# Second expert weights converted inside the first expert steps, GpSimd out of the conversions

### What is the reference?

```python
x = x + xattn(layernorm(x), ctx, ctx, mask, wq, wk, wv, gamma, beta, dense_w, dense_b)
def ffn(x, gate_w, w1, w2):                    # called on layernorm(x)
    top_v, top_i = jax.lax.top_k(jnp.einsum('bsd,ed->bse', x, gate_w), 2)
    gates = jax.nn.softmax(top_v, axis=-1)
    combine = jnp.sum(jax.nn.one_hot(top_i, 8) * gates[..., None], axis=-2)
    out = jnp.zeros_like(x)
    for e in range(8):
        h = jax.nn.relu(jnp.einsum('bsd,fd->bsf', x, w1[e]))
        out = out + combine[..., e, None] * jnp.einsum('bsf,df->bsd', h, w2[e])
    return out
x = x + ffn(layernorm(x), gate_w, w1, w2)
```

### What was edited?

Of the second-layer units only the first two (`EARLY`) are converted in the output pass. The other six are converted by ScalarE and VectorE at the end of expert steps 0 to 5, and TensorE's step j waits for unit max(j+1, 2) instead of for all eight; each expert gets at least one tile, so that step j never needs an expert above j. The loops of the expert steps have six written-out steps ahead of the hardware loop instead of two. GpSimd does no conversion any more: VectorE makes the remaining part of both halves in the query pass, and the two units of the plan are gone from it. Their sums of squares stay, with another scratch place. TensorE gets 40, 20 and 12 extra matmuls of 128x512 (`keep_busy`) during the plan.

```diff
+WARM = (40, 20, 12)
-        SPLIT = 2 * (2 * E - 2)
+        EARLY = 2
         def pass4(eng, step):
-            for j in range(2):
-                step(j, j)
-            with eng.Fori(1, (ST - 5) // 2) as i:
+            for j in range(E - EARLY):
+                step(j, j % 2)
+            with eng.Fori((E - EARLY) // 2, (ST - 5) // 2) as i:
...
             for k in range(TOPK * NT):
                 if k % NT == 0:
+                    keep_busy(bank[2], WARM[k // NT])
                     pe.wait_ge(spread_done, k // NT + 1)
...
             last.then_inc(slots_done, 1)
+            keep_busy(bank[2], WARM[TOPK])
...
                 wait(pe, y_done, j - 1)
+                if j < E:
+                    pe.wait_ge(wlo_done, 2 * (E + max(j + 1, EARLY)))
                 for f in range(FC):
...
-            pe.wait_ge(wlo_done, SPLIT + 2)
...
-            def leading(k, half, count, scaled=False):
+            def leading(k, half, count):
                 a, b = half * HALF, (half + 1) * HALF
-                if scaled:
-                    plain(act, (scaled_done, (count + 1) // 2))
-                    nc.scalar.copy(split(k)[0][:, a:b], unit(k)[:, a:b]).then_inc(whi_done, 1)
-                else:
-                    plain(act, (wlo_done, count - half))
-                    nc.scalar.activation(split(k)[0][:, a:b], unit(k)[:, a:b], ACT.Copy,
-                                         scale=w_scale[:, col(k)]).then_inc(whi_done, 1)
+                plain(act, (wlo_done, count - half))
+                nc.scalar.activation(split(k)[0][:, a:b], unit(k)[:, a:b], ACT.Copy,
+                                     scale=w_scale[:, col(k)]).then_inc(whi_done, 1)
...
-                if live(i, 2 * E - 4):
+                if live(i, 2 * EARLY):
                     leading2(E + (i - half) // 2, half, 2 * E + i)
...
-            act.wait_ge(wlo_done, SPLIT)
             for e in (E - 2, E - 1):
-                sum_squares(E + e, E + e + 1, w2_in[e], 16, w_sb[:, 2 * E - 2])
+                sum_squares(E + e, E + e + 1, w2_in[e], 16, x_sb[:, NT // 2:].rearrange("p t d -> p (t d)"))
             roots(2 * E - 2, 2 * E, 3)
             act.wait_ge(scale_done, 3)
-            for i, k in enumerate((2 * E - 2, 2 * E - 1)):
-                nc.scalar.activation(unit(k), unit(k), ACT.Copy, scale=w_scale[:, k:k + 1]).then_inc(scaled_done, 1)
-                act.wait_ge(scaled_done, E + i + 1)
-                act.wait_ge(wlo_done, SPLIT + i)
-                nc.scalar.copy(split2(k, 0, UNIT)[0], raw2(k, 0, UNIT)).then_inc(whi_done, 1)
...
                 if live(j - 1, ST):
                     gated(j - 1, 1 - par)
+                if isinstance(j, int) and j < E - EARLY:
+                    for half in range(2):
+                        leading2(E + EARLY + j, half, 2 * (E + EARLY + j) + half)
...
-                    raw = unit(i // 2)[:, HALF:]
-                    nc.gpsimd.tensor_tensor(raw, raw, w_scale[:, col(i // 2)].to_broadcast([P, HALF]), ALU.mult).then_inc(scaled_done, 1)
...
-                    nc.gpsimd.tensor_tensor(lo[:, HALF:], unit(k)[:, HALF:], hi[:, HALF:], ALU.subtract).then_inc(wlo_done, 1)
...
-            for i, k in enumerate((2 * E - 2, 2 * E - 1)):
-                pool.wait_ge(whi_done, SPLIT + i + 1)
-                hi, lo = split2(k, 0, UNIT)
-                nc.gpsimd.tensor_tensor(lo, raw2(k, 0, UNIT), hi, ALU.subtract).then_inc(wlo_done, 1)
...
-                if half == 0 and live(i, 2 * E):
-                    rest((i - half) // 2, 0, HALF, i)
+                if live(i, 2 * E):
+                    rest((i - half) // 2, half * HALF, (half + 1) * HALF, i)
...
-                if live(i, 2 * E - 4):
+                if live(i, 2 * EARLY):
                     rest2(E + (i - half) // 2, half * HALF, (half + 1) * HALF, 2 * E + i)
...
+            chain(ts(tiles_of[:, :], tiles_of[:, :], 1.0, None, ALU.max))
...
                 if live(j + 2, ST):
                     rows_out(j + 2, par)
+                if isinstance(j, int) and j < E - EARLY:
+                    for half in range(2):
+                        rest2(E + EARLY + j, half * HALF, (half + 1) * HALF, 2 * (E + EARLY + j) + half)
```

More of the change, by code:

```diff
@@ L768, in step2 @@
                 if live(i, 2 * E):
-                    leading((i - half) // 2, half, i, scaled=half == 1)
+                    leading((i - half) // 2, half, i)
             pass23(act, step2, LAG2)
@@ L877, in step2 @@
                     nc.gpsimd.tensor_tensor(row, row, beta_sb[:, :], ALU.add).then_inc(xb_done, 1)
-                i, half = t - CONV2 + 1, (u - CONV2 + 1) % 2
-                if isinstance(i, int) and i == 0:
-                    pool.wait_ge(scale_done, 1)
-                if half == 0 and live(i, 2 * E):
-                    raw = unit(i // 2)[:, HALF:]
-                    nc.gpsimd.tensor_tensor(raw, raw, w_scale[:, col(i // 2)].to_broadcast([P, HALF]), ALU.mult).then_inc(scaled_done, 1)
[L885 to L890, removed]
-                    nc.gpsimd.tensor_tensor(lo[:, HALF:], unit(k)[:, HALF:], hi[:, HALF:], ALU.subtract).then_inc(wlo_done, 1)
             pass23(pool, step2, LAG2)
```

### Where does the old version spend its time?

How to read it: one execution, slowest core, us unless ns; L and a number is a source line. 1 busy time by engine, 2 the same in 40 slices (tenths; PEclk the granted TensorE clock), 3 DMA queues, 4 the chain that set the end, 5 groups by cost and what they waited for, 6 DMA issues and landing times. The chain is left out here.

```text
span 506.4 us, 11357 instructions
## 1 busy us (share of the span) xinstructions
PE 393.5 (78%) x3348; PEld 279.7 (55%) x3348; DVE 284.6 (56%) x826; ACT 213.1 (42%) x421; POOL 229.2 (45%) x281
## 2 busy tenths in 40 slices
PE   6776457765759787681129999999999999999980
PEld 2333234644535454441128777777777777777750
DVE  2899769899825589968963333433334333343330
ACT  0676635666764767646302223222232222322220
POOL 0454629576223436430722555455454555544421
PEclk9999758899878879955558999999999999999995
DMA  6888920011263111440001232322332223332221
GB/s 203 279 266 288 345 109 1 2 41 42 70 220 147 53 63 64 157 145 1 0 21 34 43 53 46 52 43 44 44 53 53 44 43 47 51 53 44 32 27 16
DMA packets 22609, 42.28 MB, mean 84 GB/s; under 512 B 3393, under 2 KB 17090, under 8 KB 21410
## 3 DMA queue, kind: packets, MB, share of 16 engines
q1 hardware_dynamic: 12770, 23.01, 13.6%
q0 software_dynamic: 7488, 10.23, 12.7%
q10 hardware_dynamic: 2304, 8.39, 5.2%
HBM read 29.95 MB, written 9.57 MB: 78 GB/s over the span
## 5 line engine op out<-in xcount | busy, mean ns | idle before, releaser
L1299 DVE SCALAR_TENSOR_TENSOR x_sb<-bank,x_sb 128x512 f16<-128x512 f32 x78 | 54.0, 692 | 143.6 <-ACT x_sb L834 143.6
L626 PE MATMUL bank<-x_sb,w_sb 128*128 128x128 f16 x624 | 124.2, 222 | 0.0
L624 PE MATMUL bank<-x_sb,w_sb 128*128 128x128 f16 x624 | 124.1, 222 | 0.0
L625 PE MATMUL bank<-x_sb,w_sb 128*128 128x128 f16 x624 | 123.6, 221 | 0.0
L834 ACT ACTIVATE x_sb<-bank 128x512 f16<-128x512 f32 x78 | 46.6, 597 | 180.4 <-PE bank L626 180.4
L635 PE MATMUL bank<-w_sb,x_sb 128*128 x312 | 118.8, 382 | 0.1
L942 POOL DMA_INDIRECT out<-x_sb,row_sb x39 | 62.1, 1593 | 59.6 <-DVE x_sb L1309 56.5
L636 PE MATMUL bank<-w_sb,x_sb 128*128 x312 | 85.0, 273 | 0.0
L624 PEld LDWEIGHTS bank<-x_sb,w_sb 128*128 x624 | 61.5, 99 | 41.2 <-issue 7.4
L625 PEld LDWEIGHTS bank<-x_sb,w_sb 128*128 x624 | 61.7, 99 | 3.1
L626 PEld LDWEIGHTS bank<-x_sb,w_sb 128*128 x624 | 61.4, 98 | 1.1
(11 more groups left out here) (170 smaller groups left out, 746.5 us busy)
## 6 DMA issues: line engine op xcount, KB each, us to landing
w_sb<-in_w ACTq DMA_DIRECT2D x16, 512.0 KB, 5.1
w_sb<-in_w SPq DMA_DIRECT2D x8, 1024.0 KB, 6.9
x_sb<-in_ctxT SPq DMA_DIRECT2D x16, 128.0 KB, 4.1
w_sb<-in_xq SPq DMA_DIRECT2D x4, 512.0 KB, 6.1
x_sb<-in_xr SPq DMA_DIRECT2D x1, 2048.0 KB, 10.1
w_sb<-w_sb SPq DMA_DIRECT2D x16, 128.0 KB, 2.4
out<-wkv_sb SPq DMA_DIRECT2D x16, 128.0 KB, 1.7
x_rows<-vgb_sb SPq DMA_DIRECT2D x16, 128.0 KB, 1.8
```

The source lines that it names most:

```text
L624: nc.tensor.matmul(dst, w_hi, g_hi, start=(c == 0), stop=False)
L625: nc.tensor.matmul(dst, w_hi, g_lo, start=False, stop=False)
L626: last = nc.tensor.matmul(dst, w_lo, g_hi, start=False, stop=(c == DC - 1))
L1299: nc.vector.scalar_tensor_tensor(hT_sb[par][:, 1, a:b], hT_ps[par][half][:, :], 0.0, hT_sb[par][:, 0, a:b], ALU.max, ALU.subtract).then_in ...
```

### What were the times without the change?

| what | value |
|---|---|
| median of three runs | 510.39 us (507.0 to 511.28) |
| the profiled execution | 508.21 us, span 506.4 us |
| TensorE busy over the span | 393.5 us (78%) |
| VectorE / ScalarE / GpSimd busy | 284.6 / 213.1 / 229.2 us |
| 70 to 110 us (query pass), 40 us | VectorE 35.0, ScalarE 25.4, GpSimd 26.2, TensorE 28.2 us busy |
| 150 to 210 us (mostly output pass), 60 us | VectorE 43.3, ScalarE 39.1, GpSimd 25.6, TensorE 50.0 us busy |
| 230 to 260 us (plan), 30 us | VectorE 28.5, TensorE 4.1 us busy, granted clock 0.50 |
| 290 to 310 us (expert steps), 20 us | TensorE 20.0 us busy, granted clock 1.00 |

### Did it help?

New time over old: 0.969, so faster.

| | before | changed |
|---|---|---|
| median | 510.64 us | 494.07 us |
| ratio | | 0.969 (95% interval 0.964 to 0.974) |
| span of the profiled execution | 506.4 us | 492.4 us |

The prediction was 493.5 us, 484 to 503. The span shrank by 14.0 us; the profiled execution of before (508.21 us) lies 2.4 us under its median, so a ledger from the two traces adds up to 14 and not to 16.6.

A forecast was written before the change was run, and what follows sets the result against it. VectorE was taken to bound the plan and nearly fill the query and output passes, TensorE the remaining expert steps. Terms -7.5 - 1.5 - 5 - 5 + 2 = -17 took 510.4 to 493.5 us, range 484 to 503.

The forecast's parts named there:

- The plan: Between token passes and first expert tile: without GpSimd's conversions 7.7 us go from VectorE's chain, less 0.2 for a clamp: -7.5.
- The warming matmuls: Before the first expert tile, which ran at half clock until 268.3 us: a warm TensorE gives back about 1.5 us.
- The query pass: VectorE, busy nearly throughout, loses an estimated 15 us of stretch beside GpSimd; eight more halves add 10 us: net -5.
- The output pass: Eight of twelve halves leave a full VectorE: 10.8 us at most, about half won because of TensorE's work: -5.
- The expert steps: First six steps: VectorE gets 2.6 us and ScalarE 2.3 us more each, costing 0.3 us a step: +2.
- The strongest way to the other side: Query stretch not GpSimd's, halves add 10 us; output pass wins nothing; six expert steps stall 1.5 us each: 520 us; slower 0.03.

### Why was the prediction right in its sum, and where its terms were off?

The kernel went from 510.6 to 494.1 us, where 493.5 had been forecast. **The main cause is GpSimd's withdrawal from work beside VectorE.** In the plan it is worth 7.5 us (37.3 to 29.8 us; with only that part of the change the kernel took 503.0 us). The query pass fell by 12 us from its first to its last tile (59.0 to 47.1), and 10.5 of them came back when half of the first-layer conversions were given back to GpSimd (498.9 us). Most of that second gain was lost again to the same contention in another place. A smaller cause is the output pass, 3.5 us shorter.

- *The plan, forecast -7.5 us for the contention: right.* While GpSimd subtracted, VectorE's one-hot took 6.15 us instead of 2.29 and the operation behind it 4.60 instead of 0.81. Both fell to their undisturbed durations, and the stage shrank by 7.4 us (to 29.9) also in a kernel that had only this part. The Trainium skill, page "SBUF — State Buffer", section "Who interferes with whom", says that a VectorE instruction with two inputs in SBUF contends with a GpSimd instruction that reads SBUF, and the page says that the loser is blocked whole and not slowed. The trace agrees: VectorE's 2.29 us operation ended 2.15 us after GpSimd's had, and its 0.81 us operation 0.67 us after GpSimd's second.
- *The warming matmuls, forecast -1.5 us: wrong, they give nothing.* The step that failed took it that a TensorE kept busy in the plan would be at full clock for the first expert tile. Between the last warming matmul (245.3 us) and the first expert matmul (249.9 us) lies the gather of the rows, in which TensorE did only two groups of four transposes, 0.4 us each, and the granted clock was 0.59 and 0.55 (1.2 GHz for most of the time) in the four us after 250. From the first expert matmul to ScalarE's second half of the first tile it was 4.7 us with warming, 4.6 without, and 4.6 before the change; without the 72 matmuls the ratio to before was the same 0.969. The page "TensorE: Matmul & The Clock Gate" of the Trainium skill tells in its section "HAM oscillation — how this bites in real kernels" how a wait for DMA between groups of matmuls can throttle the engine again; the trace agrees, with a wait of 3.1 us for the first gathered rows and the clock at 0.59 after it.
- *The query pass, forecast -5 us net: the net was right, its composition was not.* From the first addition of beta to the first tile of the output pass it is 97.4 us before and 91.6 after, 5.7 us less (with rounding). But that is +8.8 - 12.0 - 2.6. The estimate of the contention (15 us of stretch, eight halves more for 10) was too small: by the mean durations of four kinds of VectorE operations before and after, about 21 us of stretch went. From the first to the last tile the pass shrank by 12 us, and with the second halves given back to GpSimd it took 57.6 us again. About 2 of these 12 us are GpSimd's additions, which had left this stretch for its head (spread over it, with no conversion on GpSimd, it took 49.3 us). And the prediction did not ask what GpSimd would do once its waits were gone: it ran its 16 additions in a row, and VectorE stood for 11.2 us at the head of the pass. Held back to the pace of the tiles, the additions let the kernel run in 485.9 us.
- *The output pass, forecast -5 us: right in kind, measured -3.5.* With six units converted there again the stretch took 66.6 instead of 63.0 us. The reason given for winning only half was wrong: it said that TensorE has 3.5 us of work in a step at its low clock. No row shows these 3.5 us; the granted clock was 0.98 from 182 to 206 us, and without the conversions the tiles came every 2.2 to 2.9 us instead of every 3.8 to 4.3. From the tenth tile to the fifteenth that won 6.6 us, close to the whole price of a half (1.35 us) for each of the five. Then 3.3 us were lost again between the fifteenth tile and the last: ScalarE waits 5.9 us there for a store of the router's input, against 3.1 before, while the last 2 MB of weights are being loaded through the same queue. That the loads cause the longer wait was not tried.
- *The expert steps, forecast +2 us: measured +0.9, and the moved conversions hardly show in it.* With two units converted there instead of six this stage takes the same 242.5 us. The 0.9 us build up over the first nine tiles, about 0.1 each, and stay the same from there on; they do so with two units in this stage as well as with six. Their cause stays open.
- *The strongest way to the other side* was that the stretch was not GpSimd's doing and that eight more halves would add 10 us to VectorE. VectorE's 128x1 multiply, 0.84 us on average beside GpSimd's conversions, took 0.15 without them, and with eight more halves on VectorE the pass became shorter. Its other two conditions, no gain in the output pass and 9 us lost in six expert steps, did not come either (3.5 us won, 0.9 lost).

So two misses nearly cancelled: the additions in a row cost 8.8 us that were not forecast, and the query pass gained about as much more than was forecast. That they nearly cancelled is luck; the sum was better than its terms.

### What carries over to other kernels?

Where GpSimd and VectorE both work on SBUF, cost a move of work by the duration of the neighbour's operations with and without the other engine beside it; the difference can be larger than the moved work. When waits or work are taken from an engine, write down what it will do next and when: what its waits used to space out will come in a row, and pacing it with a wait on a semaphore that exists already (here one line) was worth 8 us. Matmuls that are to warm TensorE gave nothing here, where 4.6 us with little work were left behind them; whether they help without such a gap was not tried. When work is taken from a stage, look at its last tile too: here a longer wait for a store took back 3.3 of 6.6 us.

### What did the runs show of the hardware?

- In these traces a row of GpSimd operations without waits between them did not let VectorE in. VectorE's blocked operation ended within 0.04 us of the last of 3, of 2 and of 16 additions (65.75 and 65.71 us, 67.23 and 67.20, 76.39 and 76.36), while the additions themselves ran at their undisturbed 0.71 us.
- The stretch is charged to operations that are too small to be suspects: 128x1 and 128x8 operations show 2 to 11 us where they take 0.15 to 0.36 us alone. Such a row is the sign of a block, and not a cost of that operation. Which of two neighbouring VectorE operations is really held is not to be seen in these rows.
- The granted clock of the kernel with warming matmuls fell only after TensorE had resumed: 1.00 through the gather's gap (245 to 250 us), 0.59 in the two us after it.
